# Attention block with experts: the first projection's low-weight pass moved last, and three neighbours in VectorE's, GpSimd's and ScalarE's order

**Profiler page.** How to read it: one execution, slowest core, us unless ns; L and a number is a source line. 1 busy time by engine, 2 the same in 40 slices (tenths; PEclk the granted TensorE clock), 3 DMA queues, 4 the chain that set the end, 5 groups by cost and what they waited for, 6 DMA issues and landing times.

```text
span 155.9 us, 3996 instructions; the slowest of 8 cores (154.0 to 155.9 us)
## 1 busy us (share of the span) xinstructions
PE 144.4 (93%) x1527; PEld 103.0 (66%) x1527; DVE 101.7 (65%) x292; ACT 79.5 (51%) x153; POOL 57.2 (37%) x126
## 2 busy tenths in 40 slices
PE   4957998999999999999998999899799999998992
PEld 4946877888557676576455676676666866666571
DVE  4769594333797977967997777787997311224363
ACT  3146977843114323232276776868477566572220
POOL 4476966993003152301823332233223430231010
PEclk9999999999999999999999999999999999998799
DMA  4989776557996349964737460022000000000003
GB/s 149 184 282 324 234 227 194 166 142 124 268 212 170 78 72 273 165 66 51 197 107 200 58 204 8 0 49 96 0 5 4 3 4 0 4 0 4 0 2 135
DMA packets 16137, 17.40 MB, mean 112 GB/s; under 512 B 2862, under 2 KB 12590, under 8 KB 15862
## 3 DMA queue, kind: packets, MB, share of 16 engines
q1 hardware_dynamic: 16118, 17.14, 43.4%
HBM read 7.93 MB, written 0.52 MB: 54 GB/s over the span
## 4 chain that ended last, share of the span: by engine, by line
PE 67%; DVE 16%; ACT 6%; DMA 5%; issue 2%; SPq 1%; POOL 1%; DVEq 0%
PE banks L1159 11%; PE banks L1193 10%; PE banks L1163 9%; PE banks L1208 9%; PE banks L1218 6%; PE banks L1091 5%; PE banks L1096 5%; DMA ks<-in_x 5%; DVE junk L829 4%; PE banks L1166 4%; PE banks L1113 2%; ACT pt L721 2%; DVE mx L832 2%; DVE rest L915 1%; PE banks L1265 1%
## 5 line engine op out<-in xcount | busy, mean ns | idle before, releaser
L721 ACT ACTIVATE pt<-banks 128x512 f32<-128x512 f32 (+5 forms) x72 | 39.9, 597 | 18.3 <-PE banks L1193 18.2
L594 POOL TENSOR_SCALAR_AFFINE_SELECT pt<-pt 32x128 f32<-32x128 f32 x64 | 18.8, 300 | 42.4 <-ACT pt L721 41.8
L1193 PEld LDWEIGHTS banks<-qs,ks 106*128 106x128 bf16 x288 | 19.6, 98 | 9.8 <-issue 4.8
L1193 PE MATMUL banks<-qs,ks 106*128 106x128 bf16 (+7 forms) x288 | 23.9, 219 | 1.1 <-ACT pt L721 0.5
L829 DVE CUSTOM_DVE_ANT_0 junk<-banks,strip 128x512 bf16<-128x512 f32 x32 | 21.5, 687 | 4.3 <-PE banks L1096 4.2
L1208 PE MATMUL banks<-pt,vg 128*32 128x128 f32 (+7 forms) x576 | 22.8, 276 | 0.2 <-POOL pt L594 0.2
L1208 PEld LDWEIGHTS banks<-pt,vg 128*32 128x32 f32 x576 | 15.2, 109 | 5.9 <-POOL pt L594 0.7
L1096 PE MATMUL banks<-ks,qs 96*128 96x512 bf16 x48 | 18.5, 390 | 0.2
L820 DVE CUSTOM_DVE_ANT_0 junk<-banks,block_strip 128x128 bf16<-128x128 f32 (+3 forms) x32 | 15.3, 487 | 3.9 <-PE banks L1091 3.4
L915 DVE SCALAR_TENSOR_TENSOR rest<-banks,bias_qk,split 128x512 f32<-128x512 f32 (+1 forms) x12 | 7.9, 660 | 13.0 <-ACT split L636 13.0
L552 POOL TENSOR_TENSOR w_lo<-ks,w_hi 128x512 fp32r<-128x512 f32 x8 | 10.3, 1298 | 16.2 <-ACT w_hi L620 16.2
(11 more groups left out here) (115 smaller groups left out, 237.5 us busy)
## 6 DMA issues: line engine op xcount, KB each, us to landing
ks<-split SPq DMA_DIRECT2D x48, 128.0 KB, 2.8
ks<-in_x SPq DMA_DIRECT2D x8, 256.0 KB, 7.3
qs<-split SPq DMA_DIRECT2D x24, 64.0 KB, 2.0
ks<-in_wk SPq DMA_DIRECT2D x4, 256.0 KB, 7.5
ks<-in_wq SPq DMA_DIRECT2D x4, 256.0 KB, 6.6
ks<-in_wv SPq DMA_DIRECT2D x1, 1024.0 KB, 9.9
wo_sb<-in_wo SPq DMA_DIRECT2D x1, 1024.0 KB, 8.4
xq_sb<-in_xq SPq DMA_DIRECT2D x2, 256.0 KB, 3.2
```

Source lines behind the costliest of these rows:

```text
L594: pool.affine_select(out=blk, in_=blk, compare_op=ALU.is_ge, fill=0.0, base=0, pattern=[[0, HG], [1, OWN]], channel_multiplier=-1).then_in ...
L721: act.activation(dst, src, ACT.Exp, scale=Q_SCALE).then_inc(s_exp, 1)
L1193: m = pe.matmul(dst, ks(t)[0:ROWS, j, kb * P:(kb + 1) * P], qs[0:ROWS, t, j, q0:q1], start=True, stop=True)
```

**Timings so far.**

- median time, lowest to highest: 159.87 us, 158.46 to 161.29
- the profiled execution's own time: 157.62 us
- its span, slowest core (core 1): 155.9 us
- spans of all cores: 154.0 to 155.9 us
- PE, DVE, ACT, POOL busy: 93%, 65%, 51%, 37%
- 10.4 to 23.9 us: PE, DVE, ACT, POOL busy: 12.02, 11.41, 10.64, 9.99 of 13.50 us
- 23.9 to 58.7 us: PE busy: 34.80 of 34.80 us

**Task.**

```python
def _layernorm(x, axis=-1, eps=1e-05):
    m = jnp.mean(x, axis=axis, keepdims=True)
    v = jnp.var(x, axis=axis, keepdims=True)
    return (x - m) / jnp.sqrt(v + eps)

# attention, 32 heads of 16; x is 2 x 1024 x 512
q = (x @ Wq.T + bq).reshape(b, l, h, hd).transpose(0, 2, 1, 3)   # k and v alike
scores = jnp.einsum('bhqd,bhkd->bhqk', q, k) / math.sqrt(hd)     # causal
out = jnp.einsum('bhqk,bhkd->bhqd', softmax(scores), v)          # then @ Wo.T + bo
# experts: 8 of rank 16, the top 2 by router
h = jnp.einsum('nd,erd->ner', flat, A)
out = jnp.einsum('ner,eor->no', h * w[:, :, None], Bm) * SCALING

x = x + attention(_layernorm(x))
x = x + experts(_layernorm(x))
```

**Change tried.** The first projection (u = 0) does high by high and low x by high w in halves, then high x by low w in one pass of 4 matmuls over all 512 columns: 20 matmuls for 24. On VectorE the norm of tile 3 comes ahead of the moments of tile 4. On GpSimd the first low weights come after tile 4's inverse deviation and shift instead of tile 2's, with a wait for the norm of tile 3; the fourth low weights wait for the first third part of a split. The last tile is transposed four matmuls sooner, in projection 2, and ScalarE takes its high half ahead of the second part of projection 1.

```diff
--- before.py
+++ after.py
@@ -70,7 +70,7 @@
 TPC = CH // P
 
 
-TILES_AT = {(0, 0): (0, 1), (0, 4): (2,), (0, 8): (3,), (0, 16): (4,), (1, 2): (5,), (1, 11): (6,), (2, 9): (7,)}
+TILES_AT = {(0, 0): (0, 1), (0, 4): (2,), (0, 8): (3,), (0, 16): (4,), (1, 2): (5,), (1, 11): (6,), (2, 5): (7,)}
 X_BANKS = (0, 1, 6, 7)
 XB = len(X_BANKS)
 
@@ -107,7 +107,7 @@
 FIRST_ON_POOL = 2
 
 
-LOW_AFTER = (2, 5)
+LOW_AFTER = (4, 5)
 
 
 def inverted(i):
@@ -548,6 +548,10 @@
             def weight_low(n):
 
                 at = PLACES[n]
+                if n == 0:
+                    pool.wait_ge(s_xh, 3)
+                if n == 3:
+                    pool.wait_ge(s_q3, 1)
                 pool.wait_ge(s_whi, n + 1)
                 pool.tensor_tensor(out=w_lo[:, at, :], in0=w_stage[:, at, :], in1=w_hi[:, at, :].bitcast(F32),
                                    op=ALU.subtract).then_inc(s_wlo, 1)
@@ -666,8 +670,8 @@
             normalise_x(7)
             part_1(1)
             xT_high(6)
+            xT_high(7)
             part_2(1)
-            xT_high(7)
             for u in range(2, NPROJ):
                 if PROJ[u][0] == "v":
                     if PROJ[u][1] == 0:
@@ -785,8 +789,8 @@
             xT_low(0)
             x_moments(3)
             xT_low(1)
+            normalise_x(3)
             x_moments(4)
-            normalise_x(3)
             xT_low(2)
             x_moments(5)
             xT_low(3)
@@ -1134,9 +1138,13 @@
                 bank = banks[:, PROJ_BANK + u % PROJ_BANKS, :]
 
                 cols = {"k": CH, "q": NQ, "v": D}[kind]
-                pieces = [(0, cols // 2), (cols // 2, cols)] if u == 0 else [(0, cols)]
                 order = ((0, 0), (0, 1), (1, 0)) if u in X_LOW_LAST else ((0, 0), (1, 0), (0, 1))
-                passes = [(c0, c1, a, b, k) for c0, c1 in pieces for a, b in order for k in range(KC)]
+                if u == 0:
+
+                    passes = [(c0, c0 + cols // 2, a, 0, k) for c0 in (0, cols // 2) for a in (0, 1) for k in range(KC)]
+                    passes += [(0, cols, 0, 1, k) for k in range(KC)]
+                else:
+                    passes = [(0, cols, a, b, k) for a, b in order for k in range(KC)]
                 for q, (c0, c1, a, b, k) in enumerate(passes):
                     for i in TILES_AT.get((u, q), ()):
                         transpose_normed(i)
@@ -1154,7 +1162,7 @@
                         pe.wait_ge(s_xlo, tokens)
                     if kind == "v" and t == 0:
                         pe.wait_ge(s_vlo if b else s_vhi, k + 1)
-                    start, stop = (a, b, k) == (0, 0, 0), (a, b) == order[-1] and k == KC - 1
+                    start, stop = q == 0, q == len(passes) - 1
                     if kind == "v":
                         m = pe.matmul(bank, xT[:, k, t * P:(t + 1) * P], (wv_hi, wv_lo)[b][:, k, :], start=start, stop=stop)
                     else:
```

**Outcome.** Change in run time: +1.0%.

The changed kernel takes 1.0105 times as long as the kernel before, 95% interval 1.0087 to 1.0122; the medians are 159.36 us and 157.56 us on the same chips. So it is slower by about 1.65 us. The ratio leaves out slow executions, such as one of 174.35 us with the cores of one die at clocks of 0.82 to 0.85; the medians count them, and differ by 1.80 us. The profiled execution took 159.47 us, with a span of 157.8 us on its slowest core.

A forecast was written before the change was run, and what follows sets the result against it. No engine full for 24 us, then TensorE busy from 23.88 to 58.70 us, so the fourth projection's start counts: 1.1 us later, plus possible tenths, about 1.2 us; forecast 160.8 us, range 158.6 to 162.6.

The forecast's parts named there:

- the sum: Fourth projection on TensorE starts near 25.0 instead of 23.88 us, 1.1 us later; with the rest shifted, about 1.2 us.
- the oversized delay: Later start of the fourth projection on TensorE, 1.1 us, making about 1.2 us in all.
- The late start of the later projections: On TensorE the fourth projection starts near 25.0 instead of 23.88 us, 1.1 us later, and the rest shifts with it.
- the sixth tile's variance: On GpSimd, at 14.13 us before, it waits for the first low-weight subtraction until 15.8; its ScalarE norm starts near 17.0.
- the first projection's end: On TensorE, near 17.5 instead of 16.3 us, as its low pass comes last; about 7.4 us of work follows.
- the late low half of the last tile: Part of this VectorE work coming late may add a few tenths of a us to the fourth projection's 1.1 us delay.
- The contention: VectorE's third part beside GpSimd's low weights, 1.84 us, should fall to the 0.69 us of its twin.
- the 0.67 us wait: TensorE's wait ahead of the fourth projection's 23.88 us start; it goes in the 159.2 us case.
- The strongest other side, 159.2 us: Norms' delay hides in slack, contention vanishes, the 0.67 us wait before 23.88 goes: 159.2 us; no separate chance given.
- the norms' delay: Later tile norms on ScalarE, the sixth near 17.0 instead of 15.34 us; hidden in slack in the 159.2 us case.

**Why the prediction held, and the step that it lacked.**

The time forecast was 160.8 us, 0.6% above the 159.87 us then known, and the measured move is 1.05%: slower and within 2%, as forecast. But the sum had one cause where there are two, and that one was oversized; that the forecast lies within about 0.7 us of the measured move is partly luck, as the missing clock (about 0.8 us) and the oversized delay (0.4 us too much) pull against each other. The sum of 1.2 us would also give 161.1 us and not the 160.8 us stated; the prediction gives no reason for the difference.

**The main cause: half of the loss is TensorE's clock, and the sum had no term for it.** The changed kernel leaves TensorE waiting 0.78 and 0.65 us in the second half of the first projection (0.31 us and nothing before, on core 1), and behind these waits the granted clock of four of eight profiled cores falls to 0.50 (1.2 GHz), from between 14 and 15.2 us on, for some 3.4 to 6.8 us. Four matmuls of 512 columns then take 2.06 us instead of 1.18. With the two waits filled by 11 matmuls that make nothing, the kernel took 1.0055 instead of 1.0105 of the time before, and no core execution of 88 had two falls or a long one, against 43 of 304 (told by the mean clock of the span, 0.978 or less; one short fall leaves 0.989, and one near 140 to 150 us comes in every kernel, the one before included). So about 0.8 us of the 1.65 us goes with the clock; 0.2 us of it may be something else, as cores of full clock too differ by that much between the two kernels (155.2 and 155.0 us). The time is that of the slowest of eight cores: two falls or a long one, on one core in seven, are found in most executions (28 of 38).

**The waits come from the low pass's new place.** The pass over the first low weights stood between the fourth tile's transpose and the arrival of its high half and kept TensorE busy. Moved last, alone, it made 1.0074 of the time before, while cores of full clock stayed at 154.3 us; with 6 filler matmuls in its 0.78 us wait it made 0.9997. The prediction priced this pass as a first projection that ends later, near 17.5 us, but had no term for what the hole it left would do. Why one core falls and its neighbour, with the same waits, does not, no run here shows.

The Trainium skill ("TensorE: Matmul & The Clock Gate", section "What's actually happening") says that a clock gate passes all or half of the pulses by how busy the engine has been of late; the trace agrees with the two levels (1.00 and 0.50). The Trainium skill (same title, section "A second HAM failure mode: psum-queue depth-cycling") tells of another kernel, in which short idles between groups of matmuls make the gate swing. This case agrees in kind: the falls came behind waits of under 0.8 us, and no profiled core fell early once these were filled.

**The late start of the later projections was the right mechanism, too large.** The forecast was that the sixth tile's variance waits behind the first low weights on GpSimd, that its norm on ScalarE comes near 17.0 instead of 15.34 us, and that the fourth projection starts 1.1 us late, in all 1.2 us. On core 1 of the changed kernel the variance started at 15.09 us, as the low weights ended, and the norm at 16.31 us; counted from the fourth tile's moments that norm is 1.45 us late (1.66 forecast). The term that was sized too large is the first projection's end: the forecast had it 1.2 us late, near 17.5 us, and the second projection started 0.91 us late. From there to the fourth projection the forecast had 7.4 us, and it took 7.32 us. So the fourth projection is 0.52 us late and not 1.1 us; the late low half of the last tile then costs its matmuls 0.29 us, forecast as "a few tenths", and the next projection starts 0.81 us late. Cores of full clock span 155.2 us against 154.4 us: 0.8 us, where 1.2 us was forecast. The low weights' new place is a part of it, 0.2 to 0.5 us: with them back behind the third tile and the waits filled the kernel took 1.0020 instead of 1.0055, and cores of full clock 154.8 instead of 155.0 us. TensorE shows them between the starts of the second and the fourth projection, 7.33 us with the low weights late and 6.87 us with them early; the earlier deviation of the fourth tile gives a part back. The remaining 0.4 us appears only when the low pass comes last and the other parts (early norm of the fourth tile, late moments of the fifth, early last tile, held fourth low weights) are there too; each alone left cores of full clock at 154.3 to 154.4 us. What joins them is the slack ahead of the fourth projection, where TensorE waited about 0.7 us in the kernel before. In the means of the profiled cores the low pass alone (its wait filled) makes the second projection start 0.41 us later and leaves 0.13 to 0.20 us of that wait, the other parts alone make it 0.71 us and use the wait up, and both together make it 1.07 us, more than there was to use: the first query projection starts at 26.69 instead of 26.27 us.

**The contention vanished as forecast, and what it gave was used up elsewhere.** VectorE's third part of the first projection went from 1.84 to 0.68 us once GpSimd's fourth low weights waited for it. The fourth tile's early norm, the early last tile and this wait together, without the other two parts, took 1.0003 of the time before. They did take the 0.67 us wait ahead of the fourth projection away, but the later moments of the fifth tile made TensorE wait 0.79 us for its norm in the first projection and start the second 0.71 us later, so that nothing was left of the gain. The Trainium skill ("SBUF — State Buffer", section "SBUF: two separate sides") has VectorE operations with two SBUF inputs and GpSimd operations lock a pair of ports for a whole instruction; the trace agrees, with 0.68 us alone and 1.84 us beside GpSimd's low weights.

**The strongest other side, 159.2 us**, needed the norms' delay to hide in slack. The 0.67 us wait did go, so a part of the delay was hidden, but not all: even with the clock kept up the changed kernel was 0.55% slower.

**What to carry to other kernels.**

Ahead of a reorder that takes work out of an engine's gap, look at what the gap becomes: where TensorE's work is what keeps its clock up, a pass that only fills a wait of half a microsecond can be worth more than its own time. With several cores, look at the clock of every core and at the slowest one, as the core on which nothing fell shows only half of the loss. And a loss of this kind can be told from lateness cheaply: fill the waits with matmuls that make nothing, and what goes away, beyond what the cores of full clock gain too, was the clock. Last, delays that share one slack do not add up from zero: two parts that each cost nothing alone, inside a wait of 0.7 us, cost 0.4 us together. Price them as a sum against that wait.

**What the runs showed of the hardware that was not expected.**

- Waits of only 0.63 to 0.78 us, close behind each other near 11.5 to 14.6 us, were followed by a clock of 0.50 on some cores. A 0.79 us wait behind ones of 0.65 and 0.31 us was not, on the eight profiled cores, and none of that kernel's 72 core executions had two falls.
- What decides whether a core falls, no run here shows: cores with the same waits and nearly the same times either fell or did not, and each fall went with about 1.0 us more of a core's span (155.2, 156.2 and 157.4 us for none, one and two).
- VectorE's third part took 1.84 us while GpSimd's low weights ran beside it, 0.68 us without them. Freeing it, together with two other parts, changed the kernel's time by nothing that can be measured (1.0003).
